# Masked graph attention: one wide mask product, bf16 products ahead of float32r ones, and a constant row over 128 rows

**Profiler page.** The page is one execution under the profiler, slowest core; times in us unless marked ns, Lnnn a source line. Parts: engine busy times, 40 slices in busy tenths (PEclk is TensorE's granted clock), DMA queues, the critical chain, the costliest instruction groups (busy, mean ns, idle before and its releaser), DMA issues. The chain is left out here.

```text
span 1904.6 us, 38324 instructions
## 1 busy us (share of the span) xinstructions
PE 1612.0 (85%) x13396; PEld 1425.3 (75%) x13396; DVE 1692.3 (89%) x4295; ACT 818.8 (43%) x1825; POOL 948.8 (50%) x903
## 2 busy tenths in 40 slices
PE   5779888898988889798898988889898888989876
PEld 4668787787877777687777878778787777778765
DVE  5679999899998999999999999989999899999965
ACT  0344535344453534445344453534445354444522
POOL 0335545465554645555464554546555364555543
PEclk7899999999999999999999999999999899999988
DMA  5312113121221312121131212312122131212200
GB/s 156 76 49 56 34 54 70 35 67 34 67 46 35 89 34 67 35 67 46 34 89 36 56 34 56 68 35 67 34 67 46 35 89 34 67 29 48 48 12 12
DMA packets 69530, 100.77 MB, mean 53 GB/s; under 512 B 10336, under 2 KB 40672, under 8 KB 69344
## 3 DMA queue, kind: packets, MB, share of 16 engines
q1 hardware_dynamic: 69344, 98.23, 20.7%
HBM read 22.69 MB, written 8.39 MB: 16 GB/s over the span
## 5 line engine op out<-in xcount | busy, mean ns | idle before, releaser
L925 POOL TENSOR_TENSOR rstd<-var_eps,half 128x2 f32<-128x2 f32 x160 | 113.9, 712 | 486.9 <-DVE var_eps L800 483.7
L806 DVE TENSOR_SCALAR y<-y,mean_var,rstd 128x256 f32<-128x256 f32 x320 | 273.1, 898 | 21.8 <-POOL rstd L925 21.8
L919 POOL TENSOR_TENSOR ht_lo<-ht,ht_hi 128x512 f16<-128x512 f32 x128 | 150.8, 1183 | 176.3 <-ACT ht L608 175.0
L822 DVE TENSOR_SCALAR shifted<-mask,head_max 128x256 bf16<-128x256 bf16 x512 | 237.4, 507 | 1.2
L919 POOL TENSOR_TENSOR ht_lo<-prob,ht_hi 128x512 f16<-128x512 f32 x128 | 147.7, 1160 | 172.6 <-ACT prob L608 172.6
L592 ACT ACTIVATE prob<-bank,neg_max 128x256 f32<-128x256 f32 x256 | 119.0, 470 | 265.8 <-DVE neg_max L745 265.8
L893 POOL TENSOR_TENSOR xres<-y,row_g 128x512 f32<-128x512 f32 x160 | 213.7, 1336 | 20.5 <-DVE y L806 20.5
L895 POOL TENSOR_TENSOR xres<-xres,row_b 128x512 f32<-128x512 f32 x160 | 207.0, 1294 | 12.5
L518 PE MATMUL bank<-stack 128*128 128x256 f32 x512 | 164.4, 352 | 51.2 <-DVE shifted L822 50.6
L607 ACT ACTIVATE ht_hi<-bank 128x512 f16<-128x512 f32 x256 | 152.8, 597 | 127.2 <-PE bank L521 105.4
L813 DVE TENSOR_REDUCE head_max<-bank 128x2 f32<-128x512 f32 x256 | 170.8, 682 | 14.2 <-PE bank L504 13.6
(11 more groups left out here) (151 smaller groups left out, 5486.4 us busy)
## 6 DMA issues: line engine op xcount, KB each, us to landing
stack<-parts SPq DMA_DIRECT2D x512, 128.0 KB, 2.4
xin<-in_x SPq DMA_DIRECT2D x32, 256.0 KB, 3.2
adj_sb<-in_adj SPq DMA_DIRECT2D x32, 256.0 KB, 3.4
out<-xres SPq DMA_DIRECT2D x32, 256.0 KB, 2.2
xt<-in_weights SPq DMA_DIRECT2D x15, 256.0 KB, 2.8
row_g<-in_rows SPq DMA_DIRECT2D x5, 128.0 KB, 3.0
row_b<-in_rows SPq DMA_DIRECT2D x5, 128.0 KB, 3.1
o<-in_weights SPq DMA_DIRECT2D x1, 256.0 KB, 4.7
```

Of the source, the lines that this page charges most:

```text
L806: a = dve.tensor_scalar(y[s][:, c, :], y[s][:, c, :], mean_var[s][:, c, 0:1], rstd[s][:, c:c + 1], ALU.subtract, ALU.mult)
L822: a = dve.tensor_scalar(shifted[s][:, r % 2, c, :], mask[s][:, c, :], head_max[s][:, r, c:c + 1], None, ALU.add)
L919: pool.tensor_tensor(ht_lo[s][:, r % 2], ht[s][r % 2][:, :, :], ht_hi[s][:, r % 2], ALU.subtract).then_inc(head_lo[s], 1)
```

**Old kernel.**

| | before |
|---|---|
| median of 3 runs | 1895.28 us (1893.87 to 1900.03) |
| span of the profiled execution | 1904.6 us |
| TensorE (PE) matmul | 1612.0 us busy, 85%, 13396 matmuls |
| weight loads (PEld) | 1425.3 us, 75% |
| VectorE (DVE) | 1692.3 us, 89% |
| ScalarE (ACT) | 818.8 us, 43% |
| GpSimd (POOL) | 948.8 us, 50% |

**Reference program.**

```python
# blocks 0 and 3 (one head), layers 0 and 4 of the kernel
sc = jnp.einsum('bld,bmd->blm', x @ Wq, x @ Wk) * scale
sc = jnp.where(adj == 0, -jnp.inf, sc)
w = jax.nn.softmax(sc, axis=-1)
y = x + jnp.einsum('blm,bmd->bld', w, x @ Wv) @ Wo + bo
x = layer_norm(y, gamma, beta)
...
# block 1 (eight heads of 32), layer 1 of the kernel
scores = jnp.einsum('bnhd,bmhd->bhnm', q, k) * scale
attn = jax.nn.softmax(jnp.where(mask, -jnp.inf, scores), axis=-1)
h = jnp.einsum('bhnm,bmhd->bnhd', attn, v).reshape(b, n, d) @ Wo + bo
...
# block 2 (one head, two layers), layers 2 and 3 of the kernel
scores = jnp.einsum('bof,bif->boi', q, kk) / SCALE
attn = jax.nn.softmax(jnp.where(mask, -1e10, scores), axis=2)
attn = jnp.where(mask, 0.0, attn)
ctx = jnp.einsum('bnd,ed->bne', jnp.einsum('boi,bid->bod', attn, x), Wc[k])
x = layer_norm(x + ctx, ln_g[k], ln_b[k])
```

**Change tried.** Four edits on TensorE. The layer score and the head score add the mask with one matmul of 512 columns into both halves of the bank, ahead of the products, where each half had its own of 256. The transposed head score makes its four bf16 products (mask and maximum) first, then its two float32r products; before, each half began with its float32r product. The constant row is multiplied over all 128 rows of `ones` and `v_row`, not over 33. The start and stop flags follow the new order. The other engines' code and all waits are the same.

```diff
                     if added is not None:
-                        mm = pe.matmul(dst[:, c, :], ones[0:LO + 1, :], v_row[0:LO + 1, added, :], start=False, stop=True)
+                        mm = pe.matmul(dst[:, c, :], ones[:, :], v_row[:, added, :], start=False, stop=True)
...
+                pe.matmul(dst, identb[:, :], mask[s][:, :, :], start=True, stop=False)
                 for c in range(C):
                     k = slice(c * P, (c + 1) * P)
-                    pe.matmul(dst[:, c, :], identb[:, :], mask[s][:, c, :], start=True, stop=False)
                     if l in (0, 4):
                         for e in range(C):
                             mm = three(dst[:, c, :], g_hi[s][:, e, k], g_lo[s][:, e, k], xt_hi[s][:, e, :],
-                                       xt_lo[s][:, e, :], False, e == C - 1)
+                                       xt_lo[s][:, e, :], False, c == C - 1 and e == C - 1)
                     else:
-                        mm = pe.matmul(dst[:, c, :], qk[s][:, 0, k], qk[s][:, 1, :], start=False, stop=True)
+                        mm = pe.matmul(dst[:, c, :], qk[s][:, 0, k], qk[s][:, 1, :], start=False, stop=(c == C - 1))
...
-                for c in range(C):
-                    pe.matmul(dst[:, c, :], identb[:, :], mask[s][:, c, :], start=True, stop=False)
+                pe.matmul(dst, identb[:, :], mask[s][:, :, :], start=True, stop=False)
+                for c in range(C):
                     mm = pe.matmul(dst[:, c, :], stack[s][:, q % 2, 0, r % 2, c * P:(c + 1) * P],
-                                   stack[s][:, q % 2, 1, r % 2, :], start=False, stop=True)
+                                   stack[s][:, q % 2, 1, r % 2, :], start=False, stop=(c == C - 1))
...
                 for k in range(C):
                     kk = slice(k * P, (k + 1) * P)
-                    pe.matmul(dst[:, k, :], stack[s][:, q % 2, 1, r % 2, kk], stack[s][:, q % 2, 0, r % 2, :],
-                              start=True, stop=False)
                     for c in range(C):
-                        mm = pe.matmul(dst[:, k, c * P:(c + 1) * P], shifted[s][:, r % 2, c, kk], identb[:, :],
-                                       start=False, stop=(c == C - 1))
+                        pe.matmul(dst[:, k, c * P:(c + 1) * P], shifted[s][:, r % 2, c, kk], identb[:, :],
+                                  start=(k == 0 and c == 0), stop=False)
+                for k in range(C):
+                    kk = slice(k * P, (k + 1) * P)
+                    mm = pe.matmul(dst[:, k, :], stack[s][:, q % 2, 1, r % 2, kk], stack[s][:, q % 2, 0, r % 2, :],
+                                   start=False, stop=(k == C - 1))
                 mm.then_inc(scored_t[s], 1)
```

**Effect.** The kernel needs nearly the same time, 0.23% less.

The changed kernel takes 1894.33 us (median of 19 runs, 1887.27 to 1900.39), the kernel before 1898.5 us (19 runs): the ratio is 0.9977, 95% interval 0.9966 to 0.9988. That is 4 us faster where 24 us were forecast.

A forecast was written before the change was run, and what follows sets the result against it. The prediction took VectorE (92% busy) as the fuller queue over TensorE (87%). TensorE savings of 45, 10 and 5 us summed to 60 us, of which 40%, 24 us, was passed on: 1871 us, range 1850 to 1892.

The forecast's parts named there:

- TensorE's saving: On TensorE, three places: constant row, transposed head score and mask products together give 60 us less TensorE time.
- For the constant row it took 45 us: 33-row matmul and the 128-row one behind it: 0.39 us less, 128 times, 50 us at most, some 45 us.
- I pass on 40% of it: Whole kernel: of 60 us TensorE time, 40%, an estimate as both queues are nearly full, reaches the time: 24 us.
- The bf16 order: Transposed head score: one change of type fewer saves 0.04 us, 256 times: 10 us of TensorE time.
- The wide mask product: Layer and head scores: one 512-column mask product saves perhaps 0.015 us in 384 places: 5 us of TensorE time.
- The rival, float32r weight loads that no longer hide: Behind mask or bf16 products: 0.1 us in 640 places eats the 60 us, giving 1903 us; slower had chance 0.05.
- That VectorE's queue holds back the gain: Steady stretch: VectorE is 92% busy, so a shorter TensorE gives back at most VectorE's 137 us of idle time.

**Why the prediction was wrong.**

The prediction was 1871 us, from 60 us less TensorE time of which 40% would reach the end; 1894.33 us were measured, 4 us faster than before and not 24.

The main cause: the largest saving, the constant row, was made ahead of waits for VectorE (and one for ScalarE), so TensorE only came to these waits earlier and waited longer. In the changed kernel the waits behind the products with a constant row are 153.6 us; with the constant row put back on 33 rows they are 122.7 us, 31 us less, and the kernel took 1892.32 us, no longer than with it. A second loss comes on top, the clock. With the constant row alone changed the kernel was 0.83% slower (1913.75 us): its loop repeats every 113 us or so, and the 15 us behind a wait that had grown to 2.13 us ran at a granted clock of 0.89, not 1.00, in 9 of 13 repeats. With ten idle products (256 columns each, their result overwritten) put into that wait this stretch stayed at 1.00 and the kernel took 1898.63 us, 15 us less, though TensorE did more. That is still no faster than the kernel before with the same ten products, 1897.41 us.

Point by point:

- TensorE's saving was sized well. The prediction added up 60 us; the two kernels with the ten idle products in each have TensorE busy 1622.8 and 1566.7 us at nearly the same clock, 56 us less. For the constant row it took 45 us.
- The step that failed is "I pass on 40% of it". A share of the whole was taken from two totals, 92% and 87% busy. It is no property of the kernel: ten products more of 1.15 us per repeat of the loop cost nothing ahead of the wait (the kernel before with them: 1897.41 us against 1896.59 us without) and 15 us at the head of the query and key projection, where TensorE is busy without a break (1909.79 us against 1894.33 us). The constant row's share was zero, and below zero through the clock.
- The clock was in none of the terms. In the changed kernel the stretch behind that wait was at 0.89 in only 2 of 13 repeats, though the wait was as long (2.11 us against 2.13). But 15 us that begin 55 us later were at 0.89 in 9 of 13, in 2 before.
- The bf16 order was priced at 10 us of TensorE time and gave nothing by itself (1894.54 us, ratio 0.9998).
- The wide mask product was priced lowest, at 5 us of TensorE time, and was the only edit that gained by itself: 1889.59 us, ratio 0.9966, 6 us. The 40% came out for the head edits together (6 of 15 us), but by luck: one of them passed on all and the other nothing.
- The rival, float32r weight loads that no longer hide, did not come: a head score took 0.45 to 0.46 us after the change against 0.47, a transposed one 0.52 against 0.55. The kernel got slower with the constant row alone by another way.
- That VectorE's queue holds back the gain was half right. With the shift (the addition of a head's negative maximum to the mask) moved from VectorE to ScalarE, VectorE was 182 us less busy and the kernel only 7 us faster. With every second graph's shift moved, and the ten products, the four edits were worth 30 us (1863.87 to 1833.81 us), more than the forecast; up to 10 us of that can be the clock, which was 0.968 with the edits and 0.963 without.
- VectorE's shift itself became slower in the changed kernel, 548 ns against 507 on the mean. It took 549 ns also with the constant row back on 33 rows, and 524 and 525 ns in the two kernels with the ten products that differ in the constant row alone and take the same time. So it is not why the constant row gave nothing; what it took from the other edits is not shown.

**What to carry to other kernels.**

Price a saving where it is made: follow the engine to its next wait, and if that wait ends on another engine, count nothing until that engine is relieved, whatever the totals say. Where a dense stretch follows a wait, look at the granted clock of that stretch in several periods of the loop, before and after; a few idle products in the wait are worth a trial when it falls. Then look at the whole loop again: with every shift on ScalarE the ten products mended this stretch, low spells came elsewhere, and the time stayed (1862.97 to 1861.73 us). Relieve the engine that the waits end on first, in part, and the savings made elsewhere then count: here the version with every second shift on ScalarE, the change and ten idle products took 1833.81 us, 3.4% less than before.

**What the runs showed of the hardware that was not expected.**

- One product of 33 rows among products of 128 cost 0.31 us, and the 128-row product behind it 0.32 us, where the usual pace is 0.12; with all 128 rows both took the usual time. The Trainium skill, page "TensorEngine Tiling (Array Packing)", section "Key Properties", says that changing the tiling mode drains TensorE. That would fit; no run here shows whether 33 rows change the mode.
- More work made a kernel faster: with the constant row alone changed, 1.15 us of idle products per repeat of the loop took it from 1913.75 to 1898.63 us, because the products behind them kept the 2.4 GHz level (0.12 us each) and did not fall to 1.2 GHz (0.21 us each).
- One 512-column bf16 product with the identity in the place of two of 256 made a head score 0.02 us shorter, and the kernel with this edit alone was 6 us faster, while about 42 us saved ahead of waits by the constant row gave nothing.
